# A selective scan on one core: where GpSimd forms the w tiles of the next unit

**Profile.** How to read it: one execution, slowest core, us unless ns; L and a number is a source line. 1 busy time by engine, 2 the same in 40 slices (tenths; PEclk the granted TensorE clock), 3 DMA queues, 4 the chain that set the end, 5 groups by cost and what they waited for, 6 DMA issues and landing times. The chain is left out here.

```text
span 5003.8 us, 62615 instructions
## 1 busy us (share of the span) xinstructions
PE 3999.9 (80%) x21463; PEld 2609.4 (52%) x21463; DVE 2873.5 (57%) x4125; ACT 2269.1 (45%) x4056; POOL 2060.3 (41%) x1028
## 2 busy tenths in 40 slices
PE   8999999999869997999964776777677769794661
PEld 3444444444357775655643655665566547583220
DVE  2553554535442223477877877887688869485115
ACT  1332323323232222254454876887688869331120
POOL 4331323303012221022226867886788769430231
PEclk8999999999989998999986988999899989896786
DMA  3111221211120002122214112022110110465997
GB/s 110 58 41 56 69 85 43 52 59 52 44 93 18 34 34 85 70 98 96 93 70 144 51 66 87 35 68 76 60 68 35 68 68 10 154 234 175 283 306 240
DMA packets 186765, 448.35 MB, mean 90 GB/s; under 512 B 18208, under 2 KB 19872, under 8 KB 185984
## 3 DMA queue, kind: packets, MB, share of 16 engines
q1 hardware_dynamic: 164016, 376.33, 22.3%
q0 software_dynamic: 18256, 60.19, 4.2%
q10 hardware_dynamic: 4224, 8.39, 0.4%
HBM read 266.31 MB, written 127.94 MB: 79 GB/s over the span
## 5 line engine op out<-in xcount | busy, mean ns | idle before, releaser
L1417 POOL TENSOR_TENSOR sc_hb<-sc_w,sc_b_all 128x2048 f32<-128x2048 f32 x256 | 1154.6, 4546 | 18.2 <-DMA sc_b_all<-bc_d 15.7
L1489 PE MATMUL sc_turn<-sc_ident,sc_hb 128*128 128x128 f32 x4096 | 671.1, 288 | 417.5 <-ACT sc_h_T L1441 202.6
L1451 ACT ACTIVATE sc_decay<-sc_dt,sc_a_neg 128x512 f32<-128x512 f32 x1024 | 802.6, 784 | 338.3 <-DVE sc_hb L1556 334.0
L1441 ACT ACTIVATE sc_h_T<-sc_turn,sc_c_col 128x512 f32<-128x512 f32 x1024 | 793.6, 775 | 20.2 <-PE sc_turn L1489 17.7
L1489 PEld LDWEIGHTS sc_turn<-sc_ident,sc_hb 128*128 128x128 f32 x4096 | 453.0, 144 | 640.9 <-ACT sc_h_T L1441 365.1
L1556 DVE TENSOR_TENSOR_SCAN sc_hb<-sc_decay,sc_hb 128x512 f32<-128x512 f32 x512 | 604.9, 1216 | 174.3 <-POOL sc_hb L1417 159.2
L1556 DVE TENSOR_TENSOR_SCAN sc_hb<-sc_decay,sc_state,sc_hb 128x512 f32<-128x512 f32 x512 | 613.9, 1265 | 154.0 <-POOL sc_hb L1417 146.5
L1495 PE MATMUL sc_y_acc<-sc_ident,sc_h_T 128*128 128x128 f32 x4096 | 617.5, 279 | 0.0
L1495 PEld LDWEIGHTS sc_y_acc<-sc_ident,sc_h_T 128*128 128x128 f32 x4096 | 496.7, 145 | 0.1
L340 ACT ACTIVATE at_probs<-at_sc_T 128x512 f32<-128x512 f32 (+3 forms) x768 | 319.0, 503 | 272.9 <-PE at_sc_T L430 223.1
L517 DVE TENSOR_REDUCE at_part_max<-at_misc 128x1 f32<-128x512 f32 (+3 forms) x512 | 287.8, 587 | 107.8 <-PE at_misc L399 52.1
(11 more groups left out here) (258 smaller groups left out, 7078.2 us busy)
## 6 DMA issues: line engine op xcount, KB each, us to landing
ex_w<-in_w SPq DMA_DIRECT2D x32, 1536.0 KB, 9.8
sc_b_all<-bc_d SPq DMA_DIRECT2D x32, 1024.0 KB, 12.2
ex_w<-in_w SPq DMA_DIRECT2D x32, 768.0 KB, 14.9
at_q_st<-at_high SPq DMA_DIRECT2D x128, 128.0 KB, 3.4
sz_d<-fr_sz SPq DMA_DIRECT2D x64, 256.0 KB, 2.0
xs_d<-fr_xs SPq DMA_DIRECT2D x64, 256.0 KB, 2.0
dt_d<-fr_soft SPq DMA_DIRECT2D x64, 256.0 KB, 2.1
sc_dt<-dt_d SPq DMA_DIRECT2D x16, 1024.0 KB, 5.1
```

The source lines that it names most:

```text
L1417: pool.tensor_tensor(hb[:, n % STATE_SLOTS], w[:, i % 2], b_all[:, i // 2, n].unsqueeze(1).broadcast_to([P, GROUP, CHUNK]), ALU.mult)\
L1441: act.activation(h_T[:, (n * BLOCKS + k) % TURN_SLOTS], turn_b[k % 2][:], ACT.Copy, scale=c_col[:, i // 2, k, n:n + 1]).then_inc(h_T_done, 1)
L1451: act.activation(decay[c % 2][:], dt[:, i % 2, c], ACT.Exp, scale=a_neg[:, i % 2 * GROUP + c, n:n + 1]).then_inc(decay_done, 1)
L1489: last = pe.transpose(turn_b[k % 2][:, c], hb[:, n % STATE_SLOTS, c, k * P:(k + 1) * P], ident[:])
```

**Starting point.**

| what | value |
|---|---|
| time, median of 3 runs | 5001.35 us (4990.62 to 5009.61) |
| profiled execution | 5005.33 us, span 5003.8 us |
| granted TensorE clock, mean of the span | 0.905 |
| input products L1417, first and last start | 2686.1 and 4251.7 us |
| L1417 GpSimd, 256 input products | 1154.6 us busy, 4546 ns each |
| L1407 GpSimd, 60 w pieces | 76.6 us busy, 1277 ns each; 341.5 us idle before them, until the sz load |
| L1451 + L1441 ScalarE, 2048 activations | 802.6 + 793.6 us busy (they overlap in the records) |
| busy in all: PE, DVE, ACT, POOL | 3999.9, 2873.5, 2269.1, 2060.3 us |

**Reference program.**

```python
def step(h, inp):
    u_t, dt_t, B_t, C_t = inp
    dA = jnp.exp(dt_t[:, :, None] * A[None])
    h = h * dA + (dt_t * u_t)[:, :, None] * B_t[:, None, :]
    y = jnp.einsum('bdn,bn->bd', h, C_t)
    return (h, y)
...
y = y + x * D[None, :, None]
y = y * jax.nn.silu(z)
```

**Modification.** Of the three constants on one line, `WEIGH_AT` goes from 2 to 8 and `WEIGH_EVERY` from 4 to 2. The w pieces of the next unit, and with the first of them the wait for the three loads, thereby stand behind the input products of states 8, 10, 12 and 14 instead of 2, 6, 10 and 14. Nothing else changes, neither in the work nor in the buffers.

```diff
 BEHIND = 2
-GATE_AT, WEIGH_AT, WEIGH_EVERY = 2, 2, 4
+GATE_AT, WEIGH_AT, WEIGH_EVERY = 2, 8, 2
 SKIP_AT = 4
```

**Effect.** Faster: a run takes 6.5% less time than it did.

The kernel after takes 4675.3 us (median of 4 runs, 4671.05 to 4676.58) against 5003.16 us before (4 runs, 4990.62 to 5009.61): a ratio of 0.9346, 95% interval 0.9327 to 0.9366, 327.9 us less.

The account below looks back on a forecast made before the run. The prediction took VectorE to bound the scan, except for one hole per unit while GpSimd waits for loads. Removing 15 stalls of 20.4 us (306 us), less 6 us for new small waits, saves 300 us: 4701 us, range 4675 to 4755.

Parts of the forecast that it names:

- GpSimd would reach the wait after the landing: At GpSimd's first w piece, moved behind state 8: arrival at about 3313.5, 2.6 us after the loads land, later with full slots.
- the denser pieces would be absorbed: GpSimd's w pieces every second state: about 0.7 us lost four times, 2.8 us in all, covered by its lead of one product.
- 15 stalls at 20.4 us: VectorE's waits for GpSimd's input product in the scan: 15 of 16 removed, 306 us in all.
- new small waits: In the scan, ScalarE and TensorE have little slack at the denser pace: 6 us taken off the saving.
- about 1.3 us: Small waits after some of VectorE's stalls in the scan, said to be removed along with the stalls.
- VectorE's pace: In the scan VectorE sets the pace: 1.197 us a scan, some 79 us for 64 scans and 4 gates.
- The rival by which unbroken load would bring the clock down: TensorE's clock falls to half in the scan: a unit some 144 us, the time about 5,690 us; called unlikely.
- one dense stretch of 25 us: TensorE in the scan before: PE busy 22.68 of 25 us at clock 1.00, taken as holding the denser pace already.

**Why the prediction was right, and which terms were mis-sized.**

**The main cause.** The w pieces of the next unit need loads that are issued only after VectorE's gate and SyncE's store, and they land about 15 us after the gate. GpSimd stood at the first piece behind state 2, idle for 341.5 us in all, and had no input product ready for state 3; VectorE, which had used up the products in hand, idled with it: 305.8 us, some 21 in each of 14 units. Behind state 8 GpSimd arrives 2.5 to 4.8 us after the landing in the two units looked at, it waits for no load at all, and VectorE's waits for it are 5.3 us, nearly all at the start. The kernel went from 5003.2 to 4675.3 us by it. That the wait is the cause, and not the places of the pieces, two runs show: with the pieces moved to 8, 10, 12 and 14 but the wait left behind state 2, the kernel took 4993.2 us; with the pieces left at 2, 6, 10 and 14 but dt and x loaded ahead of the gate, it took 4678.6 us.

**That GpSimd would reach the wait after the landing: right.** The forecast put it 2.6 us behind the landing, and somewhat later with full slots; it was 4.8 us in one unit and 2.5 in the next. With the first piece behind state 6 GpSimd arrives some 5 to 6 us before the landing, and that kernel takes 65.8 us more (4741.1 us); behind state 4 it is 208.5 us more (4883.8 us). One input product takes 4.5 us, so by its arrival state 8 has a margin of about one product or less; state 7 was not run. The Trainium skill, DMA: Bandwidth & Descriptors, section "Rules for kernel authors", advises to issue a DMA early, compute, and wait on its semaphore late; by that rule both the early load and the late wait should pay, and the runs agree, 4678.6 and 4675.3 us.

**That the denser pieces would be absorbed: right, on the condition given.** The forecast was a loss of 0.7 us for each, taken from a lead of one product. In the kernel after, VectorE has one wait of 0.36 us for an input product within the units; in the kernel with the first piece behind state 6, where the hole has used up the lead, it shows 0.72 us at a piece. For the size of one product the Trainium skill, GPSIMD Engine Reference, section 3.1, gives 4497 ns for a `tensor_tensor` addition of 2048 fp32 elements; the trace agrees for the multiplication here, with 4546 ns before and 4560 after.

**The price of the stalls: three terms mis-sized.** The forecast took 15 stalls at 20.4 us, 306 us, less 6 us for new small waits: a saving of 300 us. Measured were 327.9, of them 325.7 in the scan. First, the stalls: there are 14 behind a gate, of 20.6 to 23.0 us, one of 6.4 in the first unit, and a wait of 5.0 at the start that stays. What went was 300.5 us; the forecast's product is the sum of all 16 waits, so its wrong count cost it only 5.5 us. Second, the small waits: no new ones came, and VectorE's waits for ScalarE fell from 16.1 to 1.3 us, so where the sum has minus 6 it needed plus 14.8; the "about 1.3 us" that the forecast named beside a stall was never added. Third, the spacing: the sum has nothing for it, and some 10 us came from it. The forecast read VectorE's pace, 1.197 us a scan and 79 us a unit, in a stretch right behind a hole, whose first 11 scans come 1.228 us apart; a unit of the kernel after takes 78.1 us. These errors add up to 25.7 us net, which took the time to the edge of the stated range, 0.3 us inside it. That it stayed inside is luck.

The period of a unit holds all three terms: 14 x (100.9 - 78.1) = 318.9 us, and 6.8 from the first unit. With the forecast's pace of 79 it would have given 14 x 21.9 = 306.6, some 313 us in all: nearer than 300, and still too small.

**What a stall costs beyond itself.** In the hole TensorE idled 21 us, and in the 6 us behind it its granted clock was 0.50 (1.2 GHz); four turns took 1.11 us there and 0.60 later, and the eight transposes back behind them 1.91 and 1.04. ScalarE waited for turns, and VectorE for ScalarE. How much of these waits is the clock, and how much the refilling of the chain behind a hole, no run separates.

```profile
3319.30 1.11 PE L1489 MATMUL sc_turn<-sc_ident,sc_hb 128*128 128x128 f32 x4 [21.06 <-ACT sc_h_T L1441]
3320.21 1.91 PE L1495 MATMUL sc_y_acc<-sc_ident,sc_h_T 128*128 128x128 f32 x8
...
3324.45 0.60 PE L1489 MATMUL sc_turn<-sc_ident,sc_hb 128*128 128x128 f32 x4
```

In a unit of the kernel after the clock is 1.00 throughout. The rival by which unbroken load would bring the clock down did not occur, though the forecast had only one dense stretch of 25 us to rest on: the clock went up, from 0.905 to 0.932 over the span and from 0.89 to 0.99 in the scan.

**What sets the pace now.** The forecast said VectorE. The rows put ScalarE as near, and no run tests it. Over 78 us ScalarE is busy for 76.6 and idle for 1.4, while it waits for VectorE at the gates. Its two activations per scan come 1.18 to 1.19 us apart, as the scans do, while just behind a gate, when a decay lay ready, four scans without a carried state took 4.5 us, 1.13 each. VectorE was busy for 77.55 of the same 78 us by its records, and GpSimd idled for 0.9, so the three are close.

**What to carry to other kernels.**

When an engine that feeds others also has to wait for a slow transfer, compare two times from one period of the trace: when the transfer lands, and when the engine gets to the wait. A wait can be put off behind work that does not need it, or the transfer issued earlier; either removes the stall, and both are worth nothing beyond the point where the wait no longer blocks. Price the change by the period of the repeated unit, not by the sum of the stalls alone; read the pace away from a stall, and count in the trace how many units have it. Look at the feeder's lead before crowding its side work: a denser schedule is free only while there is a lead. And a feeder that is nearly as busy as the engine it feeds has little idle time to give away: here, with the first piece behind state 6, GpSimd waited 73.5 us for loads, and the kernel took 65.8 us more than with it behind state 8.

**What the runs showed of the hardware that was not expected.**

Behind an idle stretch of TensorE the slow start reached the other engines: in one unit before, with TensorE's granted clock at 0.50, ScalarE waited twice 0.81 us for turns that ran at the lower level or stood behind work that did, and VectorE 0.52 and 0.80 us for ScalarE. And the scan of the kernel after, whose matmuls are nearly all transposes of 128x128, held a granted clock of 1.00 in each of the three stretches of 78 us looked at (0.99 over its 1280 us), with PE busy for 71 of 78 us. The stages behind the scan, which the change does not touch, took 8 us less in the profiled run after (from about 4280 to the end 723 us, against 715 from 3960), within what runs of the kernel before differ by (4990.62 to 5009.61 us).
